# K turned by VectorE in blocks and put in order through DRAM, instead of by TensorE

## The edit

Only the first four K cells (filled while the kernel starts) are still turned by TensorE. For the other 60, VectorE scales K in its PSUM bank one unit later than before and turns it in 32x32 blocks into the area of `khat`; SyncE stores that to DRAM behind the store of the probabilities; ScalarE issues the four reads into `kT` one unit later, and multiplies by the norm weights in place in units 0 to 3 of the next iteration. ScalarE's squares of K write to the same area as the blocks and so wait for the store of the cell before. The order of columns in `kT` changes, so the scores read K in four pieces of 32 columns.

```diff
-        kT = kT_all.rearrange("p (c b h k) -> p c b h k", c=CELLS, h=2, b=NB)
+        kT = kT_all.rearrange("p (c i b h k) -> p c i b h k", c=CELLS, i=4, h=2, b=NB)
+        k_blocks = khat_all
...
+            def put_k(turned, cell):
+                sp.wait_ge(k_blk, turned)
+                sp.dma_start(k_dram[cell], k_blocks).then_inc(k_out, 16)
...
                 if since(it, s, 2):
                     put_p(turned, s % 2)
+                    if written:
+                        put_k(*written)
                     get_p(turned, s % 2)
...
             def k_part(n, bank):
                 act_e.wait_ge(k_done, n + 1)
+                if not isinstance(n, int) or n > CELLS:
+                    act_e.wait_ge(k_out, n * 16 - CELLS * 16)
...
+            def get_k(turned, cell):
+                act_e.wait_ge(k_out, turned * 16)
+                for j in range(4):
+                    src = k_dram[cell].rearrange("(i k) (j x) -> j k i x", i=4, j=4)
+                    act_e.dma_start(kT_all[j * 32:(j + 1) * 32, cell * 512:(cell + 1) * 512].rearrange("k (i x) -> k i x", i=4),
+                                    src[j]).then_inc(k_in, 16)
+
+            def weigh_k(turned, c):
+                act_e.wait_ge(k_in, turned * 64)
+                t = kT_all[:, c * 512:(c + 1) * 512]
+                nc.scalar.activation(t, t, ACT.Copy, scale=kw).then_inc(kT_set, 1)
...
                     if since(it, s, 2):
                         softmax(i - 2)
+                    if k_read(it, s):
+                        get_k(*k_read(it, s))
                     q_part(i, q_bank(it, s))
...
+                    if k_weighted(it, s):
+                        weigh_k(*k_weighted(it, s))
                     if k:
                         k_part(k[0], k[2])
...
             def scale_k(n, bank):
                 dve.wait_ge(k_pow, n + 1)
-                V.tensor_tensor(khat[:, :, :, :], by_pair(bank),
+                V.tensor_tensor(khat[:, :, :, :] if isinstance(n, int) and n < CELLS else by_pair(bank), by_pair(bank),
...
+            def turn_kb(n, bank):
+                dve.wait_ge(k_set, n + 1)
+                turn_blocks(bank, k_blocks).then_inc(k_blk, 1)
...
                     if since(it, s, 2):
                         row_max(i - 2)
-                    if taken and not (start and s <= CELLS):
-                        k_turned(*taken)
...
                     if since(it, s, 4):
                         o_low(i - 4)
+                    if k_before(it, s):
+                        scale_k(*k_before(it, s))
+                        turn_kb(*k_before(it, s))
...
-                    if k_turn(it, s):
-                        turn_k(*k_turn(it, s))
+                    if first_turn(it, s) is not None:
+                        turn_k(first_turn(it, s))
...
-                            pe.wait_ge(kT_set, it * CELLS + (s - 1))
+                            pe.wait_ge(k_blk, it * CELLS + (0 if s == 5 else s - 5))
...
-                    last = mm(ps_s[:, r * HD:(r + 1) * HD], qT[:, r * P:(r + 1) * P], kT[:, c, r // 2, hh, :], start=True, stop=True)
+                    last = mm(ps_s[:, r * HD:(r + 1) * HD], qT[:, r * P:(r + 1) * P], kT[:, c, :, r // 2, hh, :], start=True, stop=True)
```

More of the change, by code:

```diff
@@ L40, with flamingo_block @@
     ROWS += _n
-def flamingo_block(nc, x, ctx_rows, g_xattn, g_ffn, wq, wk, wv, wo, qnw, knw, gate_w, gate_b, w1, b1, w2, b2, consts, x2_dram, p_dram, q_dram, out):
+def flamingo_block(nc, x, ctx_rows, g_xattn, g_ffn, wq, wk, wv, wo, qnw, knw, gate_w, gate_b, w1, b1, w2, b2, consts, x2_dram, p_dram, q_dram, k_dram, out):
     fp32, f32r, i32 = mybir.dt.float32, mybir.dt.float32r, mybir.dt.int32
@@ L224, in flamingo_block @@
             "q_squared", "q_eps", "q_rsqrt", "qhat_set", "q_blocks_turned", "q_out", "qT_in"))
-        k_sq, k_eps, k_pow, k_set = (sem(n) for n in ("k_squared", "k_eps", "k_rsqrt", "khat_set"))
+        k_sq, k_eps, k_pow, k_set, k_blk, k_out, k_in = (sem(n) for n in ("k_squared", "k_eps", "k_rsqrt", "khat_set", "k_blocks_turned", "k_out", "kT_in"))
         vhi_set, vlo_set, kT_set = (sem(n) for n in ("v_hi_set", "v_lo_set", "kT_set"))
@@ L269, in k_ahead, with first_turn, k_before, k_written @@
             return s - CELLS if s >= CELLS and not is_last(it) else None
-        def k_turn(it, s):
-            if isinstance(it, int) and it == 0 and 1 <= s <= CELLS:
-                return s - 1, s - 1, k_bank(True, s - 1)
+        def first_turn(it, s):
+            return s - 1 if isinstance(it, int) and it == 0 and 1 <= s <= CELLS else None
+        def k_before(it, s):
             if s > CELLS and not is_last(it):
-                return it * CELLS + (s - 1), s - 5, k_bank(False, s - 5)
+                return it * CELLS + (s - 1), k_bank(False, s - 5)
             if s == 0 and not (isinstance(it, int) and it == 0):
-                return it * CELLS + 3, 3, k_bank(False, 3)
+                return it * CELLS + 3, k_bank(False, 3)
             return None
-        def k_taken(it, s):
-            if isinstance(it, int) and it == 0 and 1 <= s <= CELLS:
-                return k_turn(it, s)
+        def k_written(it, s):
+            if s > CELLS and not is_last(it):
+                return it * CELLS + (s - CELLS), s - 5
+            if s == 0 and not (isinstance(it, int) and it == 0):
+                return it * CELLS, 3
+            return None
+        def k_read(it, s):
             if s > CELLS + 1 and not is_last(it):
-                return it * CELLS + (s - 2), s - 6, k_bank(False, s - 6)
+                return it * CELLS + (s - 5), s - 6
             if s < 2 and not (isinstance(it, int) and it == 0):
-                return it * CELLS + 2 + s, 2 + s, k_bank(False, 2 + s)
+                return it * CELLS + (s - 1), 2 + s
+            return None
+        def k_weighted(it, s):
+            if s < CELLS and not (isinstance(it, int) and it == 0):
+                return it * CELLS + (s - 3), s
             return None
@@ L518, in get_q @@
                     sp.dma_start(qT[j * 32:(j + 1) * 32, :].rearrange("k (i x) -> k i x", i=4), src[j]).then_inc(q_in, 16)
+            def put_k(turned, cell):
+                sp.wait_ge(k_blk, turned)
+                sp.dma_start(k_dram[cell], k_blocks).then_inc(k_out, 16)
             def unit_loads(it, s):
+                written = k_written(it, s)
+                if written and not isinstance(written[0], int):
+                    written = sp.snap(written[0]), written[1]
                 if since(it, s, 1):
@@ L1011, in o_low, with first_turned @@
                                 as_fp32(oT_hi[:, :, :, :]), ALU.subtract).then_inc(oTlo_set, 1)
-            def k_turned(n, c, bank):
-                dve.wait_ge(tk_done, n + 1)
-                V.tensor_scalar(kT[:, c, :, :, :].rearrange("p b h k -> p (b h k)"), bank, kw, None, ALU.mult).then_inc(kT_set, 1)
+            def first_turned(c):
+                dve.wait_ge(tk_done, c + 1)
+                V.tensor_scalar(kT_all[:, c * 512:(c + 1) * 512].rearrange("p (i x k) -> p x i k", i=4, x=2 * NB),
+                                k_bank(True, c).rearrange("p (x i k) -> p x i k", x=2 * NB, i=4), kw, None, ALU.mult).then_inc(kT_set, 1)
             def k_sum(n):
@@ L1288, in iteration @@
                     i = it * UNITS + s
-                    new, taken = k_new(it, s), k_taken(it, s)
+                    new = k_new(it, s)
                     if since(it, s, 2):
                         row_max(i - 2)
-                    if taken and not (start and s <= CELLS):
-                        k_turned(*taken)
                     if since(it, s, 5):
@@ L1314, in iteration @@
                         turn_p(i - 2)
-                    if taken and start and s <= CELLS:
-                        k_turned(*taken)
+                    if first_turn(it, s) is not None:
+                        first_turned(first_turn(it, s))
                     sum_q(i)
@@ L1341, in iteration @@
                         v_low(it, s)
-                    if new:
+                    if start and s < CELLS:
                         scale_k(new[0], new[2])
@@ L1535, in project_q, with turn_k @@
                                           for c in range(CH)], each).then_inc(q_done, 1)
-            def turn_k(n, c, bank):
-                pe.wait_ge(k_set, n + 1)
+            def turn_k(c):
+                pe.wait_ge(k_set, c + 1)
+                bank = k_bank(True, c)
                 for k in range(2 * NB):
@@ L1626, in iteration @@
                     if is_last(it) and s == 5:
-                        pe.wait_ge(kT_set, it * CELLS + CELLS)
+                        pe.wait_ge(k_blk, it * CELLS)
                     elif is_last(it) and s > 5:
@@ L1654, in iteration @@
                             pe.wait_ge(vlo_set, it * CELLS + CELLS)
+                        elif start and s == 5:
+                            pe.wait_ge(kT_set, CELLS)
                         else:
```

(5 more changed lines are left out.)

## What the kernel has to compute

```python
x = x + jnp.tanh(g_xattn[0]) * xattn(_layernorm(x), ctx, ...)
x = x + jnp.tanh(g_ffn[0]) * ffn(_layernorm(x), ...)

def xattn(latents, context, Wq, Wk, Wv, Wo, q_norm_w, k_norm_w):
    kv = jnp.concatenate([context, latents], axis=1)
    q = (latents @ Wq).reshape(bsz, q_len, HEADS, HEAD_DIM).transpose(0, 2, 1, 3)
    k = (kv @ Wk).reshape(bsz, kv_len, KV_HEADS, HEAD_DIM).transpose(0, 2, 1, 3)
    v = (kv @ Wv).reshape(bsz, kv_len, KV_HEADS, HEAD_DIM).transpose(0, 2, 1, 3)
    q = rms_norm(q, q_norm_w)
    k = rms_norm(k, k_norm_w)
    qg = q.reshape(bsz, KV_HEADS, groups, q_len, HEAD_DIM)
    scores = jnp.einsum('bhgqd,bhkd->bhgqk', qg, k) / sqrt(HEAD_DIM)
    probs = jax.nn.softmax(scores, axis=-1)
    out = jnp.einsum('bhgqk,bhkd->bhgqd', probs, v)
    ...
    return out @ Wo
```

## Where the time went without the edit

| what | value |
|---|---|
| median of 3 runs | 1633.96 us |
| profiled execution | 1638.42 us, its span 1636.6 us |
| TensorE busy (products / weight loads) | 1575.1 us (96%) / 1391.4 us (85%) |
| VectorE / ScalarE / GpSimd busy | 1195.8 (73%) / 901.1 (55%) / 660.9 (40%) us |
| chain that ended last | PE 82%, DVE 7%, DMA 3% |
| of it, the transposes of K (L1540) | 1% |
| mean traffic | 156 GB/s |

### One profiled run, no edit

The page is one execution under the profiler, slowest core; times in us unless marked ns, Lnnn a source line. Parts: engine busy times, 40 slices in busy tenths (PEclk is TensorE's granted clock), DMA queues, the critical chain, the costliest instruction groups (busy, mean ns, idle before and its releaser), DMA issues.

```text
span 1636.6 us, 32348 instructions
## 1 busy us (share of the span) xinstructions
PE 1575.1 (96%) x9420; PEld 1391.4 (85%) x9420; DVE 1195.8 (73%) x2355; ACT 901.1 (55%) x3415; POOL 660.9 (40%) x613
## 2 busy tenths in 40 slices
PE   5899999999999999999999999999999987799998
PEld 5888888888888888888888888888888875688886
DVE  5576676767878787877778777787877775597765
ACT  3554656555555555555555565556565554455443
POOL 4353544444444444544545454444444443300000
PEclk8999999999999999999999999999999998999999
DMA  4455555555565555556555555566555554411111
GB/s 163 146 176 165 175 172 168 172 174 174 174 197 170 173 171 171 173 165 193 190 175 166 179 167 174 165 192 194 165 189 166 165 167 152 142 41 45 45 45 30
DMA packets 260167, 254.56 MB, mean 156 GB/s; under 512 B 30944, under 2 KB 178656, under 8 KB 260064
## 3 DMA queue, kind: packets, MB, share of 16 engines
q1 hardware_dynamic: 240624, 219.12, 44.2%
q10 hardware_dynamic: 19440, 34.15, 5.6%
HBM read 177.08 MB, written 76.09 MB: 155 GB/s over the span
## 4 chain that ended last, share of the span: by engine, by line
PE 82%; DVE 7%; DMA 3%; issue 2%; POOL 2%; SPq 2%; ACT 1%; DVEq 0%; POOLq 0%; ACTq 0%
PE ps_kv L1520 8%; PE ps_kv L1521 8%; PE ps_kv L1522 8%; PE ps_q L1520 7%; PE ps_q L1522 7%; PE ps_q L1521 7%; PE ps_y L1520 7%; PE ps_y L1521 7%; PE ps_y L1522 6%; PE ps_s L1566 6%; PE ps_o L1520 3%; PE ps_o L1521 2%; PE ps_o L1522 2%; PE ps_kv L1540 1%; PE ps_tq L1527 1%
## 5 line engine op out<-in xcount | busy, mean ns | idle before, releaser
L668 POOL TENSOR_TENSOR w_lo<-raw,w_hi 128x512 fp32r<-128x512 f32 x316 | 406.9, 1293 | 246.4 <-ACT w_hi L749 246.2
L1520 PE MATMUL ps_kv<-w_hi,kvt_hi 128*128 128x256 f32 x1032 | 300.6, 291 | 9.2 <-DVE work L1015 9.2
L663 POOL TENSOR_TENSOR ssq<-ssq,half 128x4 f32<-128x4 f32 x128 | 140.7, 1099 | 399.7 <-DVE ssq L989 399.7
L1521 PE MATMUL ps_kv<-w_lo,kvt_hi 128*128 128x256 f32 x1032 | 295.1, 286 | 0.0
L1522 PE MATMUL ps_kv<-w_hi,kvt_lo 128*128 128x256 f32 x1032 | 294.9, 286 | 0.0
L770 ACT ACTIVATE parts<-ps_o 128x512 fp32r<-128x512 f32 x128 | 76.5, 598 | 339.2 <-PE ps_o L1522 331.9
L794 ACT ACTIVATE ps_tp<-ps_s,nmax 128x128 f32<-128x128 f32 x512 | 173.7, 339 | 89.5 <-DVE nmax L1034 89.5
L1520 PE MATMUL ps_y<-w_hi,parts 128*128 128x512 f32 x512 | 207.9, 406 | 10.2 <-DVE parts L1010 5.8
L1520 PEld LDWEIGHTS ps_kv<-w_hi,kvt_hi 128*128 128x128 f32 x1032 | 200.0, 194 | 13.1 <-DVE work L1015 10.2
L1520 PE MATMUL ps_q<-w_hi,kvt_hi 128*128 128x512 f32 x504 | 209.6, 416 | 1.3 <-DVE kvt_lo L985 0.7
L1521 PE MATMUL ps_y<-w_lo,parts 128*128 128x512 f32 x512 | 204.7, 400 | 0.0
(11 more groups left out here) (339 smaller groups left out, 3455.0 us busy)
## 6 DMA issues: line engine op xcount, KB each, us to landing
raw<-in_L_xattn_Wq SPq DMA_DIRECT2D x128, 256.0 KB, 3.1
q_scratch<-work ACTq DMA_DIRECT2D x128, 256.0 KB, 2.4
work<-q_scratch SPq DMA_DIRECT2D x512, 64.0 KB, 2.1
raw<-in_L_xattn_Wo SPq DMA_DIRECT2D x128, 256.0 KB, 3.1
p_scratch<-work SPq DMA_DIRECT2D x128, 256.0 KB, 2.0
work<-p_scratch SPq DMA_DIRECT2D x512, 64.0 KB, 2.2
raw<-in_L_xattn_Wk SPq DMA_DIRECT2D x30, 256.0 KB, 3.1
raw<-in_L_xattn_Wv SPq DMA_DIRECT2D x30, 256.0 KB, 2.9
```

The source lines that it names most:

```text
L663: pow_ = lambda out, a, n: nc.gpsimd.tensor_tensor(out, a, half[:, 0:n], ALU.pow)
L668: nc.gpsimd.tensor_tensor(piece_home(w_lo, it, j), raw_piece(it, j), as_fp32(piece_home(w_hi, it, j)), ALU.subtract).then_inc(w_lo_set, 1)
L1520: mm(out, a_hi_, b_hi_, start=k == 0, stop=False)
L1521: mm(out, a_hi_, b_lo_, start=False, stop=False)
```

## On the chip

The kernel now needs 0.71% more time.

The kernel after takes 1646.47 us (median of 4 runs, 1643.97 to 1647.64) against 1633.81 us before: ratio 1.0071, 95% interval 1.0058 to 1.0084.

A forecast was written before the change was run, and what follows sets the result against it. The prediction took TensorE to bound the attention phase: 26 us given back by 60 K cells, less 4 us of TensorE's waiting, gives 22 us, so 1612 us, between 1603 and 1629.

The forecast's parts named there:

- TensorE bounds the attention phase, and taking the transposes off it shortens each K unit: Attention phase: TensorE, busy for all 500 us, sets the time; each of 60 K cells gives back 0.44 us, 26 us.
- The added work on VectorE and ScalarE delays the queries by 2.5 us: Turned queries: VectorE's passes (about 0.7 us) and ScalarE's reads make them some 2.5 us late, within 3.4 us of slack.
- 1.80 us for the reads: ScalarE ahead of its squares of Q: issuing four reads per cell, costed at the 1.80 us they cost SyncE.
- The squares of K wait for the store, and the delay passes from unit to unit: ScalarE's squares of K wait perhaps 2 us; delay can pass through three units, costing TensorE some 4 us in all.
- a ring as the way to the other side: Store, landing, squares, sums of K and VectorE's next unit outlast a unit: 42 us against 26, 1650 us; any slowdown over 0.2%: 0.10.

## Afterwards

### Why the prediction was wrong

The prediction was 1612 us, faster; the kernel became 0.7% slower. The main cause: the change has two costs on ScalarE, and together they cost 26.4 us (1646.5 us against 1620.1 with both taken away) where the prediction allowed 4. One is a ring of waits through the store of K, the other is that ScalarE's lengthened loop has its code fetched again at the turns of iterations 4 to 7. (An iteration has 8 units of some 10 us; the K units are the four of them in which TensorE turned a K cell.)

- **TensorE bounds the attention phase, and taking the transposes off it shortens each K unit: right.** In the undisturbed iterations the K units went from 10.46 to 10.05 us. The size was read as 0.44 us per cell and 26 us; the trace after shows 0.41 less, and 0.02 to 0.03 us more in each of the other units, so 1.5 us per iteration and 23 us for 15.
- **The added work on VectorE and ScalarE delays the queries by 2.5 us: too much for most units.** In iterations 2 and 3 the squares of Q started at 3.14 us into most units against 3.11 before, and the turned queries of the K units were ready up to 1.1 us later, not 2.5. ScalarE issues the four reads of K while its exps run; the timeline below shows it, in a unit that began late. But single reads took over 1 us to issue, and then the squares of Q waited: 2.67 us in iteration 9, at a place where no packet of code is under way and the same wait stands in all four kernels with the change. The prediction had allowed 1.80 us for the reads in every such unit; what the few slow ones cost, no run here prices.

```profile
441.13 0.36 ACTq L818 DMA_DIRECT2D work<-k_scratch  x1
441.38 0.33 ACT L834 ACTIVATE ps_tp<-ps_s,nmax 128x128 f32<-128x128 f32 x1
441.51 0.46 ACTq L818 DMA_DIRECT2D work<-k_scratch  x1
...
442.06 0.34 ACT L834 ACTIVATE ps_tp<-ps_s,nmax 128x128 f32<-128x128 f32 x1
442.48 0.45 ACTq L818 DMA_DIRECT2D work<-k_scratch  x1
443.13 0.28 ACT L784 ACTIVATE work<-ps_q 128x128 f32<-128x128 f32 x1 [0.60 <-issue]
...
801.31 2.21 ACTq L818 DMA_DIRECT2D work<-k_scratch  x2
803.71 0.28 ACT L784 ACTIVATE work<-ps_q 128x128 f32<-128x128 f32 x1 [2.67 <-issue]
```

- **The squares of K wait for the store, and the delay passes from unit to unit: right as a mechanism, and mis-sized.** The wait was put at 2 us and measured 2.3 on average (105.1 us in 45 waits); what it costs TensorE was given 4 us in all. With the squares in another area the kernel took 10.6 us less (1635.9), and with the second cost already gone 17.3 us less (1637.4 to 1620.1). In iterations 2 and 3 the squares start 1.6 us later too, and these iterations kept their whole gain; they have no gate passes behind the sum of the squares. That the gate passes let the delay through is read from the timeline, and no run takes them away. The prediction named a ring as the way to the other side, at 1650 us by 0.7 us of waiting in each of 60 units. That this lies near the measured 1646.5 is luck: the loss came at the turns of a few iterations, and much of it from the fetched code.
- **ScalarE's code was not looked at: the missing step.** The prediction costed what the added instructions do, not that they lengthen a loop, from 268 to 300 instructions; it put the code at nothing. At the turns behind iterations 4, 5 and 6, ScalarE stood for 2 to 5 us twice, with packets of code under way. With 8 instructions put ahead of that loop, so that it lies elsewhere, the kernel took 1637.4 us, 9.1 us less; with the ring cut as well, the same 8 instructions were worth 15.7 us. And the kernel before, its ScalarE padded with idle waits to the same length and place, became 0.42% slower (1642.5 us against 1635.4) with nothing else changed. The Trainium skill, "Runtime: NRT & Kernel Launch", section "Instruction fetch mechanics", says that a taken branch whose target is not in the engine's current window of code has to fetch it before execution goes on. The traces agree: 17 to 19 packets on the instruction queue q14 between 440 and 700 us where ScalarE stands, 3 where it does not.
- **How the two costs add.** Taken away alone they give 9.1 and 10.6 us by the medians, together 26.4. That the 6.7 us between come from both being there is not shown: each of the two single medians has an interval of 2.9 us to either side, and in the traces the spans fell from 1645.8 to 1632.8 and 1632.6 alone and to 1618.6 with both, so by 13.0, 13.2 and 27.2 us, which is all but the sum. Both show in one place: in unit 0 of iteration 5, where ScalarE came late out of the iteration before and then stood, TensorE waited 5.95 us for the low half of the probabilities:

```profile
462.87 0.58 PE L1571 MATMUL ps_o<-parts,v_hi 128*128 128x256 f32 x1 [5.95 <-DVE parts L1050]
```

What stays open: which of the 8-KB pieces of code is dropped and when. The trace shows that moving the loop by 8 instructions ended the fetches at the turns of iterations 4 to 7 and not the stand at the turn from 12 to 13, and not the rule behind it. Nor is the rest of the distance explained: 1620.1 us is 15.3 under the kernel before on that chip, and the saving in K units is 23. In its trace iterations 8, 9, 13 and 14 gain 2.2 us together where undisturbed ones gain 1.5 each, and what follows iteration 14 gains nothing.

### What to carry to other kernels

Before work is moved to an engine with idle time, follow each new wait to the end of its chain: a buffer shared by a store and by the next cell's scratch output made ScalarE, 57% busy, wait 105.1 us in all, and another area for the scratch output took all but 6.3 us of that away. Count the instructions that a loop body gains on the receiving engine as well, since here 32 more of them were enough for its code to be fetched again at three turns. A wait put down to "issue" just behind a branch, with packets on the instruction queue under way, is the sign to look for (a slow issue of a DMA gives "issue" without such packets), and a few empty instructions ahead of the loop are a cheap test.

### What was unexpected of the hardware

- The place of a loop's code, not its length alone, decided the time: with 300 instructions in the second quarter's loop the kernel took 1646.5 us, and 1637.4 with all code from that loop on 8 instructions further. The third quarter's loop, equally long, had no packet of q14 within 15 us behind its turns in the kernel after; the last loop, of iterations 12 and 13, stood in either place.
- The packets of q14 are about 8 KB each (0.58 MB in 72), those of q8 about 16 KB (0.87 MB in 53). Padding ScalarE alone raised q14 from 49 packets to 71 and left q8 at 54, so q14 carries ScalarE's code. The Trainium skill, "Runtime: NRT & Kernel Launch", section "Instruction fetch mechanics", says that an engine's code is refilled in blocks of 16 KiB. On q8 the packets agree; on q14 this trace has single packets of half that size, as those at 450.6 and 456.2 us.
- A single wait of TensorE cost more than itself: the unit took 17.65 us, 7.6 over its undisturbed 10.05, with 5.95 of waiting. The stretches of busy time below are the 6.8 us from 460.4 on and the 6.8 us behind them, in the kernel after: the granted clock is 0.50 (1.2 GHz) and then 1.00 (2.4 GHz). TensorE had stood idle from about 456.9 to 462.87.

```profile
460.40:467.20 6.80, 4.33 (x17) 4.13 (x18) 4.84 (x9) 5.21 (x16) 5.23 (x5) 0.50 0.54 177
467.20:474.00 6.80, 6.80 (x42) 6.01 (x42) 5.64 (x11) 4.77 (x20) 2.33 (x3) 1.00 0.68 192
```

"TensorE: Matmul & The Clock Gate" of the Trainium skill, section "What's actually happening", says that idleness puts the clock at 1.2 GHz and activity releases it; these rows agree. Behind the wait the products of L1572 and L1573 start 0.21 us apart (463.25 and 463.46); the same two in the kernel before, at full clock, start 0.12 apart (432.12 and 432.24). And the kernel after has three such falls, at the starts of iterations 5, 6 and 7, which the kernel before has not.
